# A graph network with attention on one core: edge loads as 96 rows and single rows, pointer compares for the low one-hots, table writes split and unchained

**Trace summary.** How to read it: one execution, slowest core, us unless ns; L and a number is a source line. 1 busy time by engine, 2 the same in 40 slices (tenths; PEclk the granted TensorE clock), 3 DMA queues, 4 the chain that set the end, 5 groups by cost and what they waited for, 6 DMA issues and landing times.

```text
span 3787.4 us, 65521 instructions
## 1 busy us (share of the span) xinstructions
PE 2456.7 (65%) x13358; PEld 1867.8 (49%) x13358; DVE 2546.1 (67%) x10400; ACT 828.5 (22%) x2626; POOL 2552.5 (67%) x2803
## 2 busy tenths in 40 slices
PE   1877756666666666666666666666766666666665
PEld 1444435555555555445555555545455545555553
DVE  4978656666666666656666666666676666666666
ACT  0544331111111111231111111111211111111112
POOL 1466537777777777357777777777377777777772
PEclk9989878888788888877888878888888888878888
DMA  1000012222222222112222222222122222222221
GB/s 57 1 0 0 0 37 53 54 54 54 54 54 54 53 54 53 35 44 54 54 53 54 54 54 53 53 54 52 42 54 54 54 54 54 54 54 53 54 54 47
DMA packets 96707, 176.90 MB, mean 47 GB/s; under 512 B 39554, under 2 KB 56840, under 8 KB 96402
## 3 DMA queue, kind: packets, MB, share of 16 engines
q0 software_dynamic: 75264, 159.11, 19.2%
q1 hardware_dynamic: 21394, 17.29, 1.6%
HBM read 168.06 MB, written 8.19 MB: 47 GB/s over the span
## 4 chain that ended last, share of the span: by engine, by line
POOL 35%; PE 19%; DVE 16%; issue 16%; DMA 5%; DVEq 4%; POOLq 3%; ACT 1%; SPq 1%; ACTq 0%
POOL rows L417 29%; PE banks L457 19%; POOL acc L366 6%; DMA rows<-table,idx 5%; DVE mov L1012 3%; DVE acc L820 2%; DVE er_e L969 2%; DVE prod L957 2%; DVE mov L1020 1%; DVEq L946 1%; POOLq L362 1%; DVE score L1005 1%; DVE most_e L978 1%; DVE most_e L977 1%; DVE score L1004 1%
## 5 line engine op out<-in xcount | busy, mean ns | idle before, releaser
L417 POOL DMA_INDIRECT rows<-table,idx x2352 | 2258.2, 960 | 750.6 <-issue 692.4
L457 PE MATMUL banks<-mov,rows 128*128 128x240 f32 x4704 | 1408.3, 460 | 1038.0 <-DVE mov L1020 1037.1
L457 PEld LDWEIGHTS banks<-mov,rows 128*128 128x128 f32 x4704 | 1054.3, 238 | 1323.3 <-issue 1084.0
L1012 DVE TENSOR_SCALAR mov<-iota,relkey 128x192 f32<-128x192 f16 x2352 | 638.0, 331 | 5.7 <-issue 0.2
L1207 ACT ACTIVATE agg_flat<-banks 128x240 f32<-128x240 f32 x1182 | 405.6, 366 | 379.1 <-PE banks L457 375.3
L457 PEld LDWEIGHTS banks<-agg_flat,wrel_sb 128*128 128x128 f32 x2784 | 470.2, 215 | 11.4 <-issue 1.1
L457 PE MATMUL banks<-agg_flat,wrel_sb 128*128 128x168 f32 x2784 | 465.1, 331 | 0.6 <-ACT agg_flat L1207 0.6
L1246 ACT ACTIVATE ex<-score 128x16 f32<-128x16 f32 x588 | 127.7, 217 | 1413.6 <-DVE score L1007 1413.1
L820 DVE TENSOR_TENSOR acc<-acc,part 128x36 f32 x1218 | 242.2, 199 | 186.5 <-ACT part L1217 19.3
L1020 DVE TENSOR_TENSOR mov<-hit,ex 128x192 f32<-128x192 f32 x588 | 212.7, 362 | 198.9 <-ACT ex L1246 149.7
L366 POOL TENSOR_TENSOR acc<-acc,agg_flat 128x12 f32 x392 | 224.0, 571 | 168.0 <-issue 100.5
(11 more groups left out here) (181 smaller groups left out, 1780.7 us busy)
## 6 DMA issues: line engine op xcount, KB each, us to landing
rows<-table,idx POOLq DMA_INDIRECT x2352
table<-rows SPq DMA_DIRECT2D x18, 257.8 KB
x_t<-h_t SPq DMA_DIRECT2D x1, 1600.0 KB, 6.5
er_b<-x_t SPq DMA_DIRECT2D x1, 1600.0 KB, 6.7
er_b<-in_x SPq DMA_DIRECT2D x1, 1562.5 KB
out_x<-er_b SPq DMA_DIRECT2D x2, 500.0 KB
out_x<-er_b SPq DMA_DIRECT2D x1, 562.5 KB
er_b<-in_edge_weight SPq DMA_DIRECT2D x1, 390.6 KB
```

The source lines that it names most:

```text
L417: pool.indirect_dma_start(rows[:, t, 0:width], None, table[:, :], bass.IndirectOffsetOnAxis(ap=idx[:, b, t:t + 1], axis=0)).then_inc(gathe ...
L457: return nc.tensor.matmul(o, a, b, start=start, stop=stop)
L1012: v.tensor_scalar(mov[:, t // GT, t % GT, 0:RC], iota16[:, 0:RC], relkey[:, bass.ds(sp_no * TS + t, 1)], None, ALU.is_equal)
```

**Timings so far.**

| | us |
| --- | --- |
| median of 3 runs | 3774.38 (3769.57 to 3779.9) |
| the profiled execution's own time | 3789.2 |
| its span | 3787.4 |
| VectorE busy | 2546.1 (67%) |
| GpSimd busy | 2552.5 (67%) |
| TensorE matmul busy | 2456.7 (65%) |
| ScalarE busy | 828.5 (22%) |
| mean granted TensorE clock | 0.835 of full speed |

**Reference program.**

```python
x = _layernorm(x + _L0_gnn_ref(x, src, dst, W, b, gamma, beta))   # segment_sum(x[src], dst), layernorm, @ W.T
for l in range(3):
    ht = jnp.einsum('nd,rdo->nro', h, W_rel[l])
    h_rel = segment_sum(ht[src, etype], dst) + h @ W_loop[l] + b_rel[l]
    z = (h @ W_gat[l]).reshape(n, 4, 32)
    el = jnp.sum(z * attn_l[l], axis=-1); er = jnp.sum(z * attn_r[l], axis=-1)
    e = jax.nn.leaky_relu(el[src] + er[dst], 0.2)
    ex = jnp.exp(e - segment_max(e, dst)[dst])
    alpha = ex / segment_sum(ex, dst)[dst]
    h_gat = segment_sum(alpha[:, :, None] * z[src], dst).reshape(n, 128) + b_gat[l]
    hc = jnp.concatenate([h_rel, h_gat], axis=1) @ W_fuse + b_fuse
    if l == 0: hc = hc * sigmoid(concat([hc, mean(edge_weight)]) @ W_gate + b_gate)
    h = jax.nn.relu(hc)
out = _layernorm(x + h)
```

**Change tried.**

- The three edge arrays are loaded as rows 0 to 95, without waiting for the padding, and rows 96 and 97 as DMAs of one row each, after it.
- The weights are issued from ScalarE's queue; x stays on SyncE, split into partitions 0 to 111 and 112 to 124.
- The low one-hots are made by two compares against a pointer to a per-partition value, instead of one compare of two broadcast tensors; the low part of the source is kept as f32.
- Each chunk of a table is written by two DMAs (112 and 13 partitions), once ScalarE has kept its rows, and no write waits for an earlier one.
- ScalarE copies el from PSUM to el_all, which VectorE did from the kept rows; the largest el is then found after one chunk of er instead of three.
- VectorE clears agg_flat and the denominator plane of acc, which GpSimd did, right after it has set el_max.

```diff
--- before.py
+++ after.py
@@ -49,7 +49,7 @@
 SPLIT = D + H
 ROW = SPLIT
 LOOPED = (CHUNKS - 1) // 2 * 2
-ER_EARLY = 3
+ER_EARLY = 1
 WR = 100
 WC = E // WR
 NR = -(-N // W)
@@ -64,10 +64,11 @@
 FAR = 1.0e30
 NONE = -1.0e28
 WIDE = 60.0
-WEIGHT_LOADS = 13 + 2 * L
+WEIGHT_LOADS = 14 + 2 * L
 EMPTY = 1.0e-37
 OUT_PARTS = ((0, 8), (8, 16), (16, N // P))
 EPS = 1e-5
+SPLITS = ((0, 112), (112, P))
 SLOPE = 0.2
 
 
@@ -194,7 +195,7 @@
         x_piece = planes[0:P, 0:3 * HI * D // 2].bitcast(BF16).rearrange("p (c k d) -> p c k d", c=3, k=HI)
         spare0 = 3 * HI * D // 2
         hi_t = planes[:, spare0:spare0 + TILES]
-        lo_t = planes[:, spare0 + TILES:spare0 + TILES + TILES // 2].bitcast(F16)
+        lo_t = planes[:, spare0 + TILES:spare0 + 2 * TILES]
         x_left = h_t[0:P, 0:HI * D]
         counts = [mov[0:P, :, :, :].rearrange("p a t c -> p (a t c)")[:, 0:HI * NB // 2].bitcast(BF16)
                   .rearrange("p (k n) -> p k n", k=HI),
@@ -236,28 +237,18 @@
 
         @block.sync
         def _(sp):
+            edges = (dst, etype, src)
+            for i, a in enumerate(edges):
+                sp.dma_start(seq_i[i][0:PAD_ROW, :], a[0:PAD_ROW * SC].rearrange("(p n) -> p n", p=PAD_ROW)
+                             ).then_inc(edges_loaded, 16)
             sp.wait_ge(S("edges_padded"), 3)
-            for i, a in enumerate((dst, etype, src)):
-                sp.dma_start(seq_i[i][0:FULL, :], a[0:FULL * SC].rearrange("(p n) -> p n", p=FULL)
-                             ).then_inc(edges_loaded, 16)
-                sp.dma_start(seq_i[i][FULL:SR, 0:LAST], a[FULL * SC:E].rearrange("(p n) -> p n", p=1)
-                             ).then_inc(edges_loaded, 16)
-            ld_w = [(w0t[:, :], w0), (wfuse_sb[:, :, :], wfuse.rearrange("(a d) o -> d a o", a=2)),
-                    (wgate_sb[:, :], wgate[0:D, :]),
-                    (wloop_sb[:, :, :], wloop.rearrange("l d o -> d l o")),
-                    (wgat_sb[:, :, :], wgat.rearrange("l d o -> d l o")),
-                    (cols[:, WTW:WTW + 1], wgate[D:D + 1, :].rearrange("a d -> d a")),
-                    (cols[:, GAMMA:GAMMA + 1], col(gamma)),
-                    (cols[:, BETA:BETA + 1], col(beta)), (cols[:, BFUSE:BFUSE + 1], col(bfuse)),
-                    (cols[:, BGATE:BGATE + 1], col(bgate)),
-                    (eweights, eweight.rearrange("(p n) -> p n", p=WR)),
-                    (x_rows, x.rearrange("(k p) d -> p k d", p=P)),
-                    (stage[3][0:P, 0:D], b0.rearrange("(q d) -> q d", q=1).broadcast_to([P, D]))]
-            for l in range(L):
-                ld_w += [(cols[:, BREL + l:BREL + l + 1], col(brel[l])), (cols[:, BGAT + l:BGAT + l + 1], col(bgat[l]))]
-            assert len(ld_w) == WEIGHT_LOADS
-            for a, b in ld_w:
-                sp.dma_start(a, b).then_inc(weights_loaded, 16)
+            for i, a in enumerate(edges):
+                for p in range(PAD_ROW, SR):
+                    width = SC if p < FULL else LAST
+                    sp.dma_start(seq_i[i][p:p + 1, 0:width], a[p * SC:p * SC + width].rearrange("(p n) -> p n", p=1)
+                                 ).then_inc(edges_loaded, 16)
+            for a, b in SPLITS:
+                sp.dma_start(x_rows[a:b], x.rearrange("(k p) d -> p k d", p=P)[a:b]).then_inc(weights_loaded, 16)
 
             sp.wait_ge(S("edges_float"), 3)
             for i, a in enumerate((attnl, attnr)):
@@ -275,13 +266,11 @@
                     sp.wait_ge(S("h_set"), CHUNKS)
                     sp.dma_start(x1_dram, h_t[:, :]).then_inc(S("x1_saved"), 16)
                 for c in range(CHUNKS):
-                    sp.wait_ge(S("table_rows"), l * CHUNKS + c + 1)
-                    if c >= 2:
-
-                        sp.wait_ge(table_written[c % 2], 16 * (l * WRITES[c % 2] + c // 2))
+                    sp.wait_ge(S("pair_kept"), (l + 1) * CHUNKS + c + 3)
                     tiles, slot = min(CT, N // P - c * CT), c * CT
-                    sp.dma_start(tables[l][c * CH:c * CH + tiles * P, :].rearrange("(k p) f -> p k f", p=P),
-                                 rows[0:P, slot:slot + tiles, :]).then_inc(table_written[c % 2], 16)
+                    for a, b in SPLITS:
+                        sp.dma_start(tables[l][c * CH:c * CH + tiles * P, :].rearrange("(k p) f -> p k f", p=P)[a:b],
+                                     rows[a:b, slot:slot + tiles, :]).then_inc(table_written[c % 2], 16)
 
                 sp.wait_ge(S("el_wide_set"), l + 1)
                 sp.nop(nofuse=True)
@@ -376,7 +365,7 @@
                     add_sums()
                 else:
                     for k in range(2):
-                        pool.wait_ge(table_written[k], 16 * WRITES[k] * stage_no)
+                        pool.wait_ge(table_written[k], 16 * len(SPLITS) * WRITES[k] * stage_no)
                     pool.wait_ge(S("el_wide_set"), stage_no)
                     pool.nop(nofuse=True)
                     pool.load(wide, el_wide[0:1, :])
@@ -444,11 +433,7 @@
                         stage_features(c, tiles, b, c + k0, h_t[:, :], "h_set", c + (stage_no * CHUNKS + 1))
                 if stage_no < L:
 
-                    nc.gpsimd.memset(acc[:, 0:2, :], 0.0)
-                    nc.gpsimd.memset(acc[:, 2, :], EMPTY).then_inc(S("sums_cleared"), 1)
-
-                    pool.wait_ge(S("rows_major"), k0 + CHUNKS + 2)
-                    nc.gpsimd.memset(agg_flat[:, :], 0.0).then_inc(S("zeros_set"), 1)
+                    nc.gpsimd.memset(acc[:, 0:2, :], 0.0).then_inc(S("sums_cleared"), 1)
 
 
         @block.tensor
@@ -720,7 +705,7 @@
                             ).then_inc(S("ident_set"), 1)
             for a in range(3):
                 if a == 0:
-                    dve.wait_ge(edges_loaded, 96)
+                    dve.wait_ge(edges_loaded, 16 * 3 * (1 + SR - PAD_ROW))
                 v.tensor_copy(seq_f[a], seq_i[a]).then_inc(S("edges_float"), 1)
             dve.wait_ge(S("edges_float"), 3)
 
@@ -914,11 +899,12 @@
                             dve.wait_ge(S("counted"), n + 1)
                             slot = g % DEPTH * GT
                             for i in range(GT):
-                                v.tensor_scalar(hot_hi[:, slot + i, :], iota16[:, 0:RW0],
-                                                relkey[:, bass.ds(k * (GB * GT) + (g * GT + i), 1)], None, ALU.is_equal)
-                            v.tensor_tensor(hot_lo[:, slot:slot + GT, :], spread(iota16[:, 0:128], 1, GT),
-                                            spread(lo_t[:, bass.ds(k * (GB * GT) + g * GT, GT)], 2, 128), ALU.is_equal
-                                            ).then_inc(S("hots_set"), 1)
+                                tile = bass.ds(k * (GB * GT) + (g * GT + i), 1)
+                                v.tensor_scalar(hot_hi[:, slot + i, :], iota16[:, 0:RW0], relkey[:, tile], None,
+                                                ALU.is_equal)
+                                ins = v.tensor_scalar(hot_lo[:, slot + i, :], iota16[:, 0:128], lo_t[:, tile], None,
+                                                      ALU.is_equal)
+                            ins.then_inc(S("hots_set"), 1)
 
                     dve.wait_ge(S("block_added"), (j + 1) * BLOCKS + 2)
                     end_round("dense_round", j, True)
@@ -1039,6 +1025,9 @@
                     lk(v.tensor_reduce(small[0:P, 8:8 + H], els, AX, ALU.min))
                     v.tensor_scalar(small[0:P, H:2 * H], small[0:P, 8:8 + H], -1.0, None, ALU.mult
                                     ).then_inc(S("el_max"), 1)
+                    dve.wait_ge(S("rows_major"), stage_no * CHUNKS + CHUNKS + 2)
+                    v.memset(agg_flat[:, :], 0.0).then_inc(S("zeros_set"), 1)
+                    v.memset(acc[:, 2, :], EMPTY)
                     dve.wait_ge(S("el_max_t"), stage_no)
                     lk(v.tensor_reduce(small[0:2 * H, 16:17], bank[5][0:2 * H, 0:P], AX, ALU.max))
                     v.tensor_scalar(small[0:2 * H, 20:20 + 2 * H], ident[0:2 * H, 0:2 * H], small[0:2 * H, 16:17],
@@ -1137,14 +1126,7 @@
                             else:
                                 ins = v.tensor_tensor(h_t[:, cc], h_t[:, cc], er_b[:, 0, cc], ALU.add)
                             ins.then_inc(S("h_changed"), 1)
-                if stage_no < L:
-
-                    k0 = stage_no * CHUNKS
-                    for c, tiles, b in chunks(dve, LOOPED):
-                        dve.wait_ge(S("pair_kept"), c + (k0 + CHUNKS + 3))
-                        v.tensor_copy(el_all[:, bass.ds(c * CT, tiles), :], rows[0:P, bass.ds(c * CT, tiles), D:SPLIT]
-                                      ).then_inc(S("table_rows"), 1)
-                else:
+                if stage_no == L:
                     for c, tiles, b in chunks(dve, LOOPED):
                         squares_sum(c, tiles, c + CHUNKS)
                     dve.wait_ge(S("var_set"), 2 * CHUNKS)
@@ -1157,6 +1139,21 @@
         @block.scalar
         def _(act):
```

(17 more changed lines are left out.)

**Effect.** The edit saved 3.0% of the run time.

| | before | after |
| --- | --- | --- |
| median of 4 runs, us | 3774.49 (3769.57 to 3779.9) | 3662.38 (3659.37 to 3666.65) |
| ratio to before, 95% interval | | 0.9703 (0.9687 to 0.972) |
| span of the profiled execution, us | 3787.4 | 3659.6 |
| GpSimd busy, us | 2552.5 | 2396.9 |
| VectorE busy, us | 2546.1 | 2523.7 |

The kernel is 112 us faster, by the medians. The two profiled executions differ by 128 us, since the one of before was a long one (3789.2 us beside a highest timed run of 3779.9); in which stretch that execution lost those 15 us isn't known.

A forecast was written before the change was run, and what follows sets the result against it. The prediction saw three limits: edge loads in the prologue, VectorE in the first layer, table writes ahead of each sweep's gathers. Gains of 38 + 15 + 24 = 77 us gave 3697 us, range 3650 to 3742.

The forecast's parts named there:

- Edges: Prologue: 97 rows seem to use few DMA engines; with 96 and no padding wait, edges land by about 12 us, worth 38.
- First layer: First layer, VectorE-bound: two pointer compares take about 0.25 us, so TensorE becomes the limit; 24 us possible, 15 counted.
- way to the slow side: First layer: new compares leave GpSimd no gap, 8 to 10 us more per block, 14 blocks, near 3790 us; slower 0.04.
- Transitions: Ahead of each sweep: split, unchained table writes end before el_wide is known, so gathers start earlier; 24 us over three layers.
- The 13: Ahead of each sweep: first gathers start about 13 us earlier, no longer waiting for table writes.
- The discount: Each layer: VectorE's sweep begins later and runs at nearly GpSimd's pace, so only 8 us counted of about 13.

**Why the prediction was right, and where its steps were wrong.**

The forecast was 3697 us, 77 us less, in a range of 3650 to 3742. The measured 3662.38 us lies in the range, and the direction is right, but the sum was 35 us short, and the part that turned out largest, the first layer, gained 53.7 us for a reason that the forecast did not have. That the total still fell into the range is luck to that extent: with 53.7 us for the first layer the sum would have been 4 us off, not 35.

**Edges, right.** The forecast took the edge loads to be slow because 97 rows use few DMA engines, and counted 38 us. The third array landed at 10.1 us instead of 50.4, and the first compare started 40.3 us earlier. With the loads put back to 97 rows and one, weights left on their new queue, it landed at 56.1 us, at 25 to 29 GB/s for most of the time. The Trainium skill's page "DMA: Bandwidth & Descriptors" (section "Why a DMA increments its semaphore by 16 and not by 1") says that a DMA runs on the largest number of engines up to 16 that divides the slowest dimension of both of its sides. By that rule 97 rows get one engine, 96 get 16, 125 partitions five and 112 sixteen; the traces agree, with 25 to 29 GB/s and 0.06 of the engines' time at 97 rows, and 85 GB/s and 0.36 to 0.38 at 125.

**First layer, the wrong step.** The forecast said that VectorE bounds it, that two pointer compares take 0.25 us where the compare of two tensors took 0.42, and that TensorE then becomes the limit, for 15 us in all. VectorE did bound it, but the other two steps did not come true. Two pointer compares took as long as one compare of two tensors: a group is 0.77 us where it was 0.75, and VectorE still sets the beat. The layer nevertheless became 53.7 us shorter, because the compare of two tensors had held GpSimd's adds. An add takes 0.21 us where VectorE stands still. Beside the old compare most took 0.57 us, and three were held for 21.5 to 33.0 us; the block of adds then came late, and VectorE waited 42.5 us inside the layer and 43.9 us at its end. After the change it waits 0 and 29.2 us. With the old compare put back alone, the adds' median was 0.57 us instead of 0.22, two adds were held for over 21 us, and the layer was 40.3 us longer; with the old compare and only 2 of 28 adds in each block, the kernel took 3658.8 us, as fast as the changed one, though part of that is a shorter end of the layer (16.1 us of waiting instead of 29.2). So it is the compare and the adds together that cost, and neither alone.

The Trainium skill's page "SBUF — State Buffer" (section "Who interferes with whom") says that a VectorE instruction with two SBUF inputs contends with a GpSimd instruction that reads SBUF. The traces agree: adds were held for over 21 us only in the three kernels with the compare of two tensors. They also show a hold far longer than one instruction: 21.5 to 45.0 us, over 84 to 178 VectorE instructions without a gap.

The misreading was in the chain of waits of before, which listed one piece of 33.0 and two of 21.5 us of GpSimd's adds. They look like a block of 28 adds, at 0.77 us each; each is one add.

```profile
158.49 32.97 POOL acc L366
...
241.40 21.48 POOL acc L366
...
343.36 21.48 POOL acc L366
```

The forecast's way to the slow side had the sign reversed, too: it feared that pointer compares would leave GpSimd no gap, and it was the tensor compare beside them that did so. Nor does its price add up: 8 to 10 us for each of 14 blocks are 112 to 140 us, so that the time would end above 3820 us even with the gains forecast for the edges and the first layer, and not near 3790.

**Transitions, right mechanism, sizes off.** The forecast had first gathers 13 us earlier and VectorE's sweep later, and discounted the gain to 8 us a layer because both seemed to run at the same pace. The first gathers came 9.5 to 9.9 us earlier. The stretch behind them was 1.3 to 1.6 us shorter too, but nearly all of that is the time of the gathers themselves (0.958 us on average instead of 0.960, 784 in a layer), which varied from one profiled execution to another. The 13 was too much, since the two clears that VectorE took over from GpSimd delay the bound on el, for which the first gather now waits: with these clears behind it the first gathers came 3.1 to 4.0 us earlier still. The discount was wrong: VectorE's sweep did start 3.6 to 6.8 us later, but a layer ended 1008 us after its first gather, as before (1009). VectorE and TensorE take about 34.1 us for a step of 28 tiles as long as gathered rows lie ready, GpSimd's gathers 35.3 us, and after 14 or 15 of 28 steps the late start was made up. With el_max found after three chunks of er instead of one, VectorE started 5 to 7 us earlier and the first gather 2.1 to 5.0 us later, and each layer was 6.0 to 8.3 us longer.

The chain of waits of the changed kernel, which follows VectorE (29%) more than GpSimd (17%), would have misled here:

```profile
DVE 29%; PE 25%; POOL 17%; issue 16%; DVEq 7%; DMA 3%; ACT 2%; POOLq 1%; ACTq 0%; SPq 0%
```

It names who was last at each step of an execution in which two engines run nearly level, not whose earlier start would shorten a layer.

**The sum.** By the profiled executions: 40.3 us in the prologue, 53.7 in the first layer, 29.3 ahead of the first gathers and 4.3 behind them (of which 4.1 lie in the gathers' own time), 127.6 of a span shorter by 127.8. The medians differ by only 112 us, as the profiled execution of before was 15 us above its median. Part by part, with the old compare the kernel was 44 us slower than the changed one, with 97 rows 56, with whole tables 37; in the profiled executions of these three, 12 to 13 us are slower gathers that belong to none of the parts.

What stays open is why a gather, at one statement, took 0.957 us on average in some profiled executions and 0.964 in others; why most adds got through beside the old compare in 0.57 us and a few were held for over 21 us; and how the gain of the transitions divides further: the split of the table writes gives 19.6 of the 29.3 us, the rest was not taken apart.

**What to carry to other kernels.**

Where VectorE and GpSimd work at the same time, look at the longest time of GpSimd's smallest instruction, not at its mean: here one 12-column add that lasted 21.5 us, where 0.21 was usual, showed that VectorE's stream held it. Choose the number of partitions of a DMA so that 16 divides it, and load the rest apart; then find which of two nearly level engines sets the end by the stretch from its start to the end of the stage, in several stages, rather than by its share of the chain.

**What the hardware showed that was not expected.**

- Single GpSimd adds of 12 columns (0.21 us alone) were held for as long as VectorE issued compares of two tensors between pointer compares without a gap: up to 33.0 us before, 24.9 us with the old compare put back, and 45.0 us with that and few adds. Each of the seven held adds ended within 0.08 us of the end of VectorE's last compare before a pause. Before, and with the old compare put back, most other adds beside it took 0.57 us; what decides is open. Among pointer compares alone the longest add was 0.54 us.
- A pointer compare of 128 columns took VectorE 0.24 us on average, one of 300 columns 0.30 us, so two instructions of 128 columns won nothing over one of 256 columns (0.43 us).
- A VectorE instruction on 4 columns, the one that sets el_max, lasted 3.31 us beside GpSimd's clear of 6,400 columns and ended with it, so the holding goes the other way, too. It stands on the path to the bound on el, and lasted as long with VectorE's clears moved behind the bound, so some 3 us ahead of a first gather may be left there; that was not tried.
